# Adding the attention mask on VectorE in place in PSUM, where TensorE had put it there as a product with the identity

## What was changed

The product of the identity with the mask goes. The products of queries and keys now start the accumulation in the bank by themselves. VectorE gets a new step, `add_mask`, just ahead of each `max`: it reads the bank, adds the mask repeated over the heads, and writes the sum to the same place. `max` waits for it.

```diff
     "vector": [
         ("newton", 1, 0), ("rotate", 0, 0), ("rotate", 0, 3), ("rotate", 0, 1), ("norm", 0, 0),
-        ("out_w", 2, 0), ("f_stats", 2, 0), ("f_apply", 2, 0), ("rotate", 0, 2), ("max", 1, 1),
-        ("norm", 0, 1), ("shift", 1, 1), ("value", 2, 0), ("max", 1, 0), ("shift", 1, 0), ("down", 2, 0),
+        ("out_w", 2, 0), ("f_stats", 2, 0), ("f_apply", 2, 0), ("rotate", 0, 2), ("add_mask", 1, 1), ("max", 1, 1),
+        ("norm", 0, 1), ("shift", 1, 1), ("value", 2, 0), ("add_mask", 1, 0), ("max", 1, 0), ("shift", 1, 0), ("down", 2, 0),
         ("sum", 1, 1), ("floor", 0, 0), ("sum", 1, 0),
     ],
...
+                elif kind == "add_mask":
+
+                    hold.filled(dve, "scores", m, i)
+                    part = hold.bank("scores", m, i)[:].rearrange("p (h c) -> p h c", c=2 * WIN)
+                    nc.vector.tensor_tensor(part, part, over_heads(mask[:, int(t > 0 or i > 0)], 8), ALU.add)\
+                        .then_inc(masked[i], 1)
                 elif kind == "max":
-
-                    hold.filled(dve, "scores", m, i)
+                    masked.wait(dve, m, i)
...
                     hold.free(pe, kind, m, i)
-                    nc.tensor.matmul(hold.bank(kind, m, i)[:].rearrange("p (h c) -> p h c", c=2 * WIN), identb[:],
-                                     over_heads(mask[:, int(t > 0 or i > 0)], HP), start=True, stop=True)
                     for g in range(HP):
                         for w2 in (2 * i, 2 * i + 1):
...
-                                                    kT[:, g, k0:k0 + 2 * WIN], start=False, stop=True,
-                                                    skip_group_check=True)
+                                                    kT[:, g, k0:k0 + 2 * WIN], start=True, stop=True)
```

More of the change, by code:

```diff
@@ L707, in layers_block @@
         v_moved = [sem(f"v_moved{t}") for t in range(OWN)]
-        max_done, exp_done = sig("max_done", 2), sig("exp_done", 2)
+        masked, max_done, exp_done = sig("masked", 2), sig("max_done", 2), sig("exp_done", 2)
         sum_done, den_ready, pn_ready = (sig(n, 2) for n in ("sum_done", "den_ready", "pn_ready"))
```

## The computation

```python
jb = jt[:, None, :]
mask = (it < jb) | (it > jb + w) | (jb == -1)
sim = jnp.einsum('bhwie,bhwje->bhwij', bq, bk2) * QK_SCALE
sim = jnp.where(mask, -jnp.finfo(sim.dtype).max, sim)
attn = jax.nn.softmax(sim, -1)
out = jnp.einsum('bhwij,bhwje->bhwie', attn, bv2)
```

## Where the time went without the edit

| | |
|---|---|
| time, median of 3 runs | 439.83 us (439.06 to 440.46) |
| profiled execution | 440.1 us, span of its slowest core 438.3 us |
| TensorE, matmuls busy | 377.1 us (86%) |
| VectorE busy | 310.6 us (71%) |
| ScalarE busy | 311.3 us (71%) |
| GpSimd busy | 236.2 us (54%) |
| mean granted TensorE clock of the slowest core | 0.948 |

### One profiled run, no edit

How to read it: one execution, slowest core, us unless ns; L and a number is a source line. 1 busy time by engine, 2 the same in 40 slices (tenths; PEclk the granted TensorE clock), 3 DMA queues, 4 the chain that set the end, 5 groups by cost and what they waited for, 6 DMA issues and landing times. The chain is left out here.

```text
span 438.3 us, 10668 instructions; the slowest of 8 cores (434.2 to 438.3 us)
## 1 busy us (share of the span) xinstructions
PE 377.1 (86%) x3846; PEld 260.9 (60%) x3846; DVE 310.6 (71%) x693; ACT 311.3 (71%) x574; POOL 236.2 (54%) x187
## 2 busy tenths in 40 slices
PE   1694968589999999999999999999999999997774
PEld 1242433347676676767667676676767767575563
DVE  2188556776787868778787787868778787785512
ACT  1355214447989798898988989788898978987632
POOL 6103411845865486665676665784667746665020
PEclk9997867789999999999999999999999999999967
DMA  7910000306113443225333162530625303113000
GB/s 210 343 60 2 0 0 0 96 21 194 50 37 87 156 113 123 65 55 188 99 117 85 50 195 72 143 85 23 220 69 147 87 2 97 49 50 93 2 7 6
DMA packets 16324, 38.35 MB, mean 87 GB/s; under 512 B 3216, under 2 KB 4624, under 8 KB 15504
## 3 DMA queue, kind: packets, MB, share of 16 engines
q1 hardware_dynamic: 16272, 37.66, 30.1%
HBM read 19.37 MB, written 0.20 MB: 45 GB/s over the span
## 5 line engine op out<-in xcount | busy, mean ns | idle before, releaser
L771 POOL TENSOR_TENSOR ts<-u 128x1024 f32<-128x1024 f32 x36 | 84.9, 2358 | 66.0 <-DVE u L941 65.6
L1040 PE MATMUL pH<-w,xT 128*128 128x512 f32 x144 | 77.9, 630 | 2.5 <-ACT xT L822 2.5
L776 POOL TENSOR_TENSOR ts<-ts,rs 128x1024 f32<-128x1024 f32 x36 | 67.7, 1902 | 10.9 <-DVE rs L931 10.9
L938 DVE TENSOR_TENSOR u<-pH,tab 128x512 f32<-128x512 f32 x72 | 49.6, 689 | 29.4 <-ACT sq L829 29.0
L782 POOL TENSOR_TENSOR pr<-pr,den 128x512 f32<-128x512 f32 x36 | 36.8, 1042 | 54.3 <-DVE den L966 54.3
L829 ACT ACTIVATE sq<-pH 128x512 f32<-128x512 f32 x72 | 42.5, 593 | 9.8 <-PE pH L1040 9.4
L941 DVE TENSOR_TENSOR u<-pH,tab 128x512 f32<-128x512 f32 x72 | 49.0, 681 | 0.0
L1049 PE MATMUL pT<-consts,ts 128*128 128x128 f32 x288 | 42.9, 285 | 5.1 <-POOL ts L776 5.1
L812 ACT ACT_TABLE_LOAD x35 | 44.9, 1283 | 0.6
L858 ACT ACTIVATE qBD<-pT 64x512 f32<-64x512 f32 x72 | 42.6, 592 | 3.3 <-PE pT L1049 2.4
L1086 PEld LDWEIGHTS pT<-pBD,vp 128*64 128x64 f32 x1152 | 36.4, 142 | 13.5 <-ACT pBD L878 12.8
(11 more groups left out here) (162 smaller groups left out, 635.8 us busy)
## 6 DMA issues: line engine op xcount, KB each, us to landing
vp<-vb SPq DMA_DIRECT2D x108, 128.0 KB, 2.4
w<-in_Wqkv SPq DMA_DIRECT2D x6, 1536.0 KB, 7.6
vp<-vb SPq DMA_DIRECT2D x60, 64.0 KB, 2.0
ffn<-in_ffn SPq DMA_DIRECT2D x6, 537.0 KB, 7.0
wo<-in_Wo SPq DMA_DIRECT2D x6, 512.0 KB, 5.9
rows<-in_rows SPq DMA_DIRECT2D x6, 192.0 KB, 5.2
consts<-in_consts SPq DMA_DIRECT2D x1, 648.0 KB, 10.8
att<-in_att SPq DMA_DIRECT2D x1, 577.5 KB, 6.9
```

The lines of the kernel that those rows point to most:

```text
L771: nc.gpsimd.tensor_tensor(ts[:, i], u1[:, i], u2[:, i], ALU.add).then_inc(added[i], 1)
L776: nc.gpsimd.tensor_tensor(part, part, bcast(rs[:, i * H:(i + 1) * H], DH), ALU.mult)\
L938: nc.vector.tensor_tensor(u1[:, j, cols].rearrange("p (h d) -> p h d", d=DH), bank[:].rearrange("p (h d) -> p h d", d=DH), over_heads(tab[ ...
L1040: nc.tensor.matmul(ring.bank(kind, m, i)[:], xT[:, l % 2, t * P:(t + 1) * P], w[:, l % 2, c * HALF:(c + 1) * HALF], start=True, stop=True) ...
```

## Timing with the edit

The kernel now needs 5.2% more time.

| | before | after |
|---|---|---|
| time, median of 4 runs | 439.91 us (439.06 to 440.46) | 462.69 us (462.48 to 463.19) |
| ratio | | 1.0521 (95% interval 1.0502 to 1.0540) |
| profiled execution | 440.1 us, span 438.3 us | 462.48 us, span 460.7 us |
| TensorE, matmuls busy | 377.1 us (86%) | 371.6 us (81%) |
| VectorE busy | 310.6 us (71%) | 335.2 us (73%) |

The change costs 22.8 us, or 5.2%. VectorE is busy 24.6 us longer and TensorE 5.5 us less; neither of the two differences is the time lost, so the turn has to be read. The ratios in this document are of fast runs alone: one run of the kernel with the add for the first bank only took 488.01 us, with four cores at a granted clock of 0.80 to 0.82, and is left out of its ratio.

A forecast was written before the change was run, and what follows sets the result against it. The prediction took VectorE's stretch from GpSimd's root to xr as the bound. Two adds, 1.44 us less 0.20 us of slack, gave about 1.2 us per turn, counted as 20 us: 439.8 + 20 = about 460 us, range 452 to 466.

The forecast's parts named there:

- VectorE's stretch to xr: VectorE's work from GpSimd's root to the residual xr, unbroken but for 0.20 us; anything put there lengthens the turn.
- TensorE's list closed the turn: Rival: TensorE's list closes the turn, adds vanish in VectorE's idle time, 12.2 us come off, 427.6 us; chance of faster 0.05.
- What the removal is worth: Mask product off TensorE, 0.34 us per bank: nothing gained, as VectorE's list is full or TensorE waits for uT anyway.
- The length of an add: Two VectorE passes over 128x512 in PSUM per turn, each 0.69 us plus 0.03 us for max: 1.44 us.
- The slack: VectorE's 0.20 us of idle time ahead of uT, taken off 1.44 us, leaving about 1.2 us per turn.
- the ends: First and last turns, taken as less tightly filled, so 20 us counted in place of 21.6 us over 18 turns.

## Looking back

### Why the prediction held, and which of its terms was off

The main cause of the measured outcome: the two adds stand in the one stretch of VectorE's list that every turn waits for, from the normalised input of the feed-forward (xn) to the residual (xr). They lengthen it from 6.51 to 7.69 us in the mean of 14 turns, and the turn from 18.78 to 19.95 us. The rest of the turn stays at 12.26 to 12.27 us. Sixteen turns that are each 1.17 us longer make 18.7 us, most of the 22.8 us lost (439.91 to 462.69 us); the rest lies in the first turn and at the end.

- **What bounds the kernel.** The prediction named VectorE's stretch to xr and not TensorE, though matmuls fill 86% of the span before. That held: with the mask left out on both engines, TensorE does 36 products less and the kernel is only 3.3 us faster (436.93 us beside 440.25 us), where 12.2 us would have come off if TensorE's list closed the turn (36 products at 0.34 us each). The Trainium skill, page "Perfetto Trace Analysis", section "Identifying the Most-Contended Engine", warns that the busy share of matmuls is no good measure of how close a kernel is to roofline, and takes occupancy for VectorE. The trace agrees on the first, with 86% busy and 3.3 us gained. On the second the place decides here: one more pass per turn in an idle place of VectorE's list, 12.4 us of busy time, left the kernel at 440.18 us, ratio 1.0000 (0.9982 to 1.0018).
- **What the removal is worth.** The prediction said that the product off TensorE gives nothing once the adds are in. That held: with the product and both adds together a turn takes 19.95 us, as with the add alone (461.52 and 462.69 us, the ratios' intervals overlap). The product does cost 0.30 us a turn in the kernel before, as a wait of VectorE ahead of uT, the gated product of the feed-forward; the first add fills just that.
- **The length of an add.** Estimated at 0.69 us from the subtraction on the same bank, and 0.03 us for the maximum that waits. Measured 687 ns and 0.03 us. With the add for the second bank alone the turn grows by 0.73 us.
- **The slack.** The prediction took off the 0.20 us that the timeline shows idle ahead of uT, and came to about 1.2 us a turn (1.44 - 0.20 = 1.24). Measured: 19.95 - 18.78 = 1.17 us. The slack was 0.30 us: without a mask the turn is 18.48 us, and from there the two adds cost 1.47 us, where 1.44 us were counted, so the two small differences nearly cancel. A pass that waits for nothing starts while the one before it ends (without a mask uT starts at 259.99 us, the 0.68 us subtraction ahead of it at 259.39 us), so a wait costs more than the idle time shown, by about 0.1 us. With the add for one bank only and the product on TensorE for the other it shows where the slack lies: the first bank's add, ahead of uT, costs 0.44 us a turn, the second's 0.73 us, together the 1.17 us of both.
- **The term that was mis-sized: the ends.** The prediction took the first and last turns for loosely filled and counted 20 us in place of 18 x 1.2 = 21.6 us. The measured 22.8 us are more, not less. By the starts of xn in the profiled executions (span 438.3 and 460.7 us, 22.4 us apart), 16 turns give 18.7 us, the first xn comes 2.1 us later, the last turn is 0.3 us shorter, and the end behind it takes 1.9 us more. So the ends gave 3.7 us, where the forecast, beside 16 turns of 1.2 us, leaves 0.8 us for them. Of the 3.7 us, 1.1 us stand on one core alone and are not shown to come from the change (last paragraph of this section).

The ends lose by TensorE's clock too. In the first turn the adds hold back VectorE's second subtraction, and ScalarE's exponential waits for it. Behind that exponential in ScalarE's list stands xT, the turned residual that TensorE needs for its next projections. Before and after, on the slowest core: the exponential, the wait of TensorE's weight loads for xT, and the granted clock behind it (stretch, length, busy us and instructions of PE, PEld, DVE, ACT and POOL, PEclk, DMA share, GB/s):

```profile
94.37 0.63 ACT L868 ACTIVATE pr<-pr 128x512 f32<-128x512 f32 x1 [0.69 <-DVE pr L957]
...
95.49 0.34 PEld L1040 LDWEIGHTS pH<-w,xT 128*128 128x128 f32 x2 [2.73 <-ACT xT L822]
```

```profile
96.00:98.00 2.00, 2.00 (x6) 1.03 (x5) 0.84 (x4) 1.46 (x5) 1.42 (x3) 0.50 0.18 46
98.00:102.00 4.00, 4.00 (x50) 2.42 (x50) 1.36 (x3) 3.00 (x6) 3.62 (x2) 0.86 0.69 174
```

```profile
95.51 0.63 ACT L868 ACTIVATE pr<-pr 128x512 f32<-128x512 f32 x1 [1.43 <-DVE pr L962]
...
96.64 0.50 PEld L1045 LDWEIGHTS pH<-w,xT 128*128 128x128 f32 x2 [5.00 <-ACT xT L822]
```

```profile
96.00:98.00 2.00, 1.36 (x2) 0.73 (x3) 1.17 (x5) 1.93 (x7) 1.62 (x2) 0.50 0.00 0
98.00:102.00 4.00, 4.00 (x12) 2.35 (x11) 2.04 (x5) 1.85 (x4) 3.42 (x3) 0.50 0.57 148
```

The first two are of the kernel before, the others of the one after. The weight loads waited 2.73 us before and 5.00 us after. Behind the wait both ran at 0.50 of 2.4 GHz, the lower level of 1.2 GHz, but before the clock rose again within the second stretch (0.86), and after it stayed at 0.50. From the end of the wait to the first xn it takes 12.42 us before and 13.38 us after, so 0.96 us of the 2.1 us by which the first xn comes later lie there; the other 1.15 us lie ahead of it. Part of the longer wait is the adds themselves, part is products that were no longer there: with the product and both adds together the wait is 4.08 to 4.33 us on the eight cores.

The length of this wait does not decide by itself whether the clock falls. Before, it was 2.73 to 2.87 us on the eight cores; three of them fell, the slowest among them, and five kept the full clock, and on these five the way from the wait to the first xn is 10.8 us. After, with 4.97 to 5.02 us, all eight fell. With the mask left out on both engines it was 3.38 to 3.55 us, and all eight kept the full clock. The Trainium skill, page "TensorE: Matmul & The Clock Gate", section "What's actually happening", has the clock set by how busy TensorE has been lately. The trace agrees in so far as all eight cores fell behind the longest wait; why three of eight fell before is open.

At the end the clock is lower as well. In the last feed-forward of the profiled execution before, and after:

```profile
434.41 0.94 PE L1128 MATMUL pT<-ffn,uT 128*128 128x128 f32 x6 [0.96 <-DVE uT L996]
```

```profile
455.02 1.65 PE L1130 MATMUL pT<-ffn,uT 128*128 128x128 f32 x6 [0.96 <-DVE uT L1001]
```

The same six products take 0.71 us longer, at a granted clock of 0.50 where it was 1.00, behind the same wait of 0.96 us. From the last xn to the start of the last add on xr it is 7.01 us before, and 7.83 or 7.87 us after, on all eight cores. What of the change does this is not shown: with the product and both adds together it is 7.86 or 7.87 us, with the add for the first bank alone 7.00 or 7.01 us, with the add for the second bank alone 7.00 or 7.01 us on six cores and 7.86 or 7.87 us on two, and with no mask at all 7.29 to 7.73 us.

The last 1.1 us of the difference lie behind that add, where the output is stored, and on the slowest core alone: from the end of the add to the end of the span it is 3.06 us there, 1.98 to 2.05 us on the other seven cores of the same execution, and 1.96 to 2.04 us on all eight before. They are not shown to come from the change; the next slowest core has a span of 460.3 us in place of 460.7 us.

### What to carry to other kernels

Follow one turn of the pipeline from the place where an engine waits back to the same place, and find the stretch in which one engine works without a break: here a pass put there cost its length every turn, less the idle time that it filled, and a pass of the same length in an idle place of that engine cost nothing, at a busy share of 71%. Work taken off an engine that waits elsewhere in the turn is worth only the wait that it ended: here 36 products gave 3.3 us, and 36 passes in their place cost 22.8 us net. Price the first and last turns by themselves: here they gave 3.7 us of the 22.4 us between the spans, at another granted clock.

### What the runs showed of the hardware

- An add on VectorE over 128x512 float32, in place in PSUM with a bf16 operand repeated over the heads, took 687 ns, about as long as a subtraction from PSUM to SBUF (686 ns).
- In this kernel dependent passes on VectorE start 0.03 us behind one another and independent ones about 0.08 us before the last one has ended, so the idle time shown ahead of an instruction understates by about 0.1 us what its wait costs (0.20 us shown, 0.30 us gained).
- The same wait of TensorE, 2.73 to 2.87 us, was followed by the lower clock on three cores of one execution and by the full clock on the other five; on another kernel a wait of 3.38 to 3.55 us left all eight at the full clock.
